# Normalising the next input on ScalarE with a scale and an offset per row, in place of VectorE

**Profiler page.** One profiled execution on the slowest core, in us unless ns is written; L12 is line 12 of the kernel. 1 busy time (PEld: TensorE's weight loads), 2 busy tenths in 40 slices (PEclk: granted clock), 3 DMA queues, 4 the chain that ended last, 5 costly groups with the idle time before them and its releaser, 6 DMA issues. The chain is left out here.

```text
span 2946.8 us, 61334 instructions
## 1 busy us (share of the span) xinstructions
PE 2793.5 (95%) x23617; PEld 1987.4 (67%) x23617; DVE 2522.0 (86%) x4174; ACT 1558.7 (53%) x3741; POOL 1404.5 (48%) x1537
## 2 busy tenths in 40 slices
PE   7999999999589999999999999998899999999998
PEld 5777777776355555555555555554788888888887
DVE  7888888887599999999999999996887887887886
ACT  6787777777244545454454545454344343443443
POOL 2443444443267777777777777776022221222222
PEclk9999999999799999999999999999999999999999
DMA  3111111110111111111111111115978788887882
GB/s 116 48 36 52 52 36 48 56 32 25 45 44 46 49 48 45 49 48 48 44 46 48 35 48 45 45 36 162 229 184 200 177 198 189 187 199 173 201 201 64
DMA packets 111266, 267.57 MB, mean 91 GB/s; under 512 B 18176, under 2 KB 63872, under 8 KB 94592
## 3 DMA queue, kind: packets, MB, share of 16 engines
q1 hardware_dynamic: 110976, 263.66, 35.3%
HBM read 211.16 MB, written 35.65 MB: 84 GB/s over the span
## 5 line engine op out<-in xcount | busy, mean ns | idle before, releaser
L111 PE MATMUL b_shared<-expert_weights,b_srcT 128*128 128x512 f16 (+1 forms) x3264 | 740.6, 376 | 40.8 <-DVE b_mixed L1104 27.1
L111 PE MATMUL c_acc<-output_weights,c_scaled 128*128 128x256 f16 x4096 | 680.1, 273 | 0.0
L111 PEld LDWEIGHTS b_shared<-expert_weights,b_srcT 128*128 128x128 f16 x3264 | 305.5, 98 | 396.6 <-DVE b_mixed L1104 47.6
L111 PE MATMUL c_acc<-expert_weights,c_scaled 128*128 128x256 f16 x2048 | 560.3, 274 | 4.7 <-DVE c_scaled L1656 4.7
L1768 ACT CAST c_scaled<-c_gated 128x1024 f16<-128x1024 f32 x256 | 259.1, 1012 | 500.3 <-DVE c_gated L1649 287.2
L1261 ACT ACTIVATE b_probs<-b_pair,b_neg_max 128x256 f32<-128x256 f32 x512 | 239.8, 478 | 481.2 <-DVE b_neg_max L1111 481.2
L317 POOL TENSOR_SCALAR a_probs<-a_probs,a_inv_sum 128x256 f32<-128x256 f32 x512 | 256.4, 519 | 438.5 <-DVE a_inv_sum L380 438.5
L937 POOL TENSOR_TENSOR b_partial<-b_mixed 128x512 f32<-128x512 f32 x256 | 351.2, 1372 | 196.3 <-DVE b_mixed L1104 187.5
L111 PEld LDWEIGHTS c_acc<-output_weights,c_scaled 128*128 128x128 f16 x4096 | 402.1, 98 | 49.5 <-issue 0.5
L1656 DVE TENSOR_TENSOR c_scaled<-c_gated,c_scaled 128x1024 f16<-128x1024 f32 x256 | 312.3, 1220 | 99.7 <-ACT c_scaled L1768 95.3
L1104 DVE TENSOR_TENSOR b_mixed<-b_shared,b_gate 128x512 f32<-128x512 f32 x512 | 347.8, 680 | 7.7 <-PE b_shared L111 7.5
(11 more groups left out here) (139 smaller groups left out, 5064.4 us busy)
## 6 DMA issues: line engine op xcount, KB each, us to landing
expert_weights<-gateT_scratch SPq DMA_DIRECT2D x256, 512.0 KB, 11.7
b_crossed<-b_plain SPq DMA_DIRECT2D x512, 32.0 KB, 1.9
headsT_scratch<-b_headsT SPq DMA_DIRECT2D x64, 256.0 KB, 2.7
expert_weights<-headsT_scratch SPq DMA_DIRECT2D x32, 512.0 KB, 11.9
a_raw_next<-in_b_weights SPq DMA_DIRECT2D x16, 656.0 KB, 3.9
b_raw_next<-in_c_wo SPq DMA_DIRECT2D x16, 512.0 KB, 4.5
a_x_in<-in_x SPq DMA_DIRECT2D x16, 256.0 KB, 3.0
a_ctx_raw<-in_ctxT SPq DMA_DIRECT2D x16, 256.0 KB, 4.2
```

The source lines that it names most:

```text
L111: mm = nc.tensor.matmul(out, lhs(a), rhs(b), start=(first and n == 0), stop=(last and n == len(PASSES) - 1))
```

**Starting point.**

- time, median of 3 runs: 2948.11 us (2943.24 to 2948.66)
- the profiled execution: its time, and the span of its trace: 2948.55 us, 2946.8 us
- mean granted TensorE clock: 0.987
- busy: PE, DVE, ACT, POOL: 95%, 86%, 53%, 48% of the span

**Reference program.**

```python
def _layernorm(x, axis=-1, eps=1e-05):
    m = jnp.mean(x, axis=axis, keepdims=True)
    v = jnp.var(x, axis=axis, keepdims=True)
    return (x - m) / jnp.sqrt(v + eps)

x = x + jnp.tanh(g_xattn[0]) * _L0_xattn_ref(_layernorm(x), ctx_1024, ...)
x = x + jnp.tanh(g_ffn[0]) * _L0_ffn_ref(_layernorm(x), ...)      # the change is in this _layernorm

def _moe_attn(x, Wq, Wk, Wv, Wo, Wsel_v, Wsel_o):                 # inside _L0_ffn_ref, ahead of its FFN
    q = _rope(jnp.einsum('bsd,hdp->bhsp', x, Wq))
    k = _rope(jnp.einsum('bsd,hdp->bhsp', x, Wk))
    gv = _gate(x, Wsel_v)                                         # sigmoid, top 2 of 8 experts
    v = jnp.einsum('bsd,bhse,hedp->bhsp', x, gv, Wv)
    att = jax.nn.softmax(jnp.einsum('bhsp,bhtp->bhst', q, k) / np.sqrt(P), axis=-1)
    o = jnp.einsum('bhst,bhtp->bhsp', att, v)
    go = _gate(x, Wsel_o)
    return jnp.einsum('bhsp,bhse,hepd->bsd', o, go, Wo)
```

**Patch.** ScalarE normalises each input with one activation per 128 rows, `scale * x + shift`, where the scale is the reciprocal deviation and the shift is minus the mean times it. GpSimd makes the shift with two more instructions behind the reciprocal deviation. The two VectorE instructions per input go. ScalarE does it in step 1 of an input where VectorE did it in step 0, and the store of the normalised rows goes from step 1 to step 2. At the start of the phase VectorE's list loses the normalising of inputs 0 and 1, and ScalarE's gets it, for input 1 behind the exponents of pair 0.

```diff
--- before.py
+++ after.py
@@ -723,7 +723,7 @@
         next_low = sb("next_low", [P, CC], F16)
         stats = sb("stats", [P, ST, 6])
         moments = sb("moments", [P, ST, 2])
-        rstd = sb("rstd", [P, ST])
+        rstd, shift = sb("rstd", [P, ST]), sb("shift", [P, ST])
         src = sb("src", [P, 2, ST, D])
         srcT = sb("srcT", [P, 2, 2, DC, S], F16)
         cos_sb, sin_sb = sb("cos", [P, 2 * S]), sb("sin", [P, 2 * S])
@@ -754,7 +754,7 @@
 
         x_loaded, rope_loaded = [sem("x_loaded0"), sem("x_loaded1")], sem("rope_loaded")
         stats_done, rstd_done, norm_done = sem("stats_done"), sem("rstd_done"), sem("norm_done")
-        rstd_ready, v_halved, dve_chain = sem("rstd_ready"), sem("v_halved"), sem("dve_chain")
+        rstd_ready, shift_done, v_halved, dve_chain = sem("rstd_ready"), sem("shift_done"), sem("v_halved"), sem("dve_chain")
         copied, crossed_loaded = sem("copied"), [sem("crossed_loaded0"), sem("crossed_loaded1")]
         crossed_cleared, crossed_scaled = sem("crossed_cleared"), sem("crossed_scaled")
         rotated, qk_high, qk_split = sem("rotated"), sem("qk_high"), sem("qk_split")
@@ -889,7 +889,7 @@
             for i in range(B):
                 store_heads_at = {2: 0, 4: 2, 6: 4}
                 for s in range(PAIRS):
-                    if (i == 0 and s == 7) or (s == 1 and 0 < i < B - 2):
+                    if (i == 0 and s == 7) or (s == 2 and 0 < i < B - 2):
                         store_src(i + 2)
                     ahead = [n for n in ((2,) if PAIRS * i + s == 1 else (i + 3,) if s == 3 else ()) if n < B]
                     for n in ahead:
@@ -925,9 +925,15 @@
             def rstd_of(i):
 
                 pool.wait_ge(stats_done, i + 1)
+                if i > 0:
+                    pool.wait_ge(norm_done, i)
                 nc.gpsimd.tensor_scalar(rstd[:], moments[:, :, 1], EPS, None, ALU.add).then_inc(rstd_ready, 1)
                 pool.wait_ge(rstd_ready, i + 1)
                 nc.gpsimd.tensor_tensor(rstd[:], rstd[:], t.minus_half[:, 0:ST], ALU.pow).then_inc(rstd_done, 1)
+                pool.wait_ge(rstd_done, i + 1)
+                nc.gpsimd.tensor_tensor(shift[:], moments[:, :, 0], rstd[:], ALU.mult).then_inc(shift_done, 1)
+                pool.wait_ge(shift_done, 2 * i + 1)
+                nc.gpsimd.tensor_scalar(shift[:], shift[:], -1.0, None, ALU.mult).then_inc(shift_done, 1)
 
             def sum_halves(g, k):
 
@@ -1003,13 +1009,6 @@
                 for st in range(ST):
                     last_ = nc.vector.bn_aggr(moments[:, st, :], stats[:, st, :])
                 last_.then_inc(stats_done, 1)
-
-            def normalise(i):
-                dve.wait_ge(rstd_done, i + 1)
-                for st in range(ST):
-                    last_ = nc.vector.tensor_scalar(src[:, i % 2, st, :], src[:, i % 2, st, :], moments[:, st, 0:1],
-                                                    rstd[:, st:st + 1], ALU.subtract, ALU.mult)
-                last_.then_inc(norm_done, 1)
 
             def make_gates(i, kinds, steps):
 
@@ -1130,15 +1129,12 @@
                 low_part(nc, next_low[:], raw_next[:], next_high[:, i, :], WS).then_inc(next_done, 1)
 
             moments_of(0)
-            normalise(0)
             x_low(0)
             moments_of(1)
             dve.wait_ge(rope_loaded, 32)
             along(0)
             along(1)
-            make_gates(0, (0,), range(0, 3))
-            normalise(1)
-            make_gates(0, (0,), range(3, 5))
+            make_gates(0, (0,), range(0, 5))
             across(0)
             make_gates(0, (0,), range(5, 7))
             qk_low(0)
@@ -1172,15 +1168,11 @@
                 if place < 2:
                     return
                 if s == 0:
-                    if 0 < i < B - 2:
-                        normalise(i + 2)
                     next_low_part(i)
                 if s in GATES_AT and more:
                     make_gates(i + 1, (0, 1), GATES_AT[s])
                 if g == 4:
                     moments_of(2)
-                if g == 6:
-                    normalise(2)
                 if s == 7 and i + 3 < B:
                     moments_of(i + 3)
 
@@ -1214,6 +1206,15 @@
             act.sem_inc(pv_done, 2)
             act.sem_inc(heads_read, 1)
 
+            def normalise(i):
+
+                act.wait_ge(x_loaded[i % 2], 16 * (i // 2) + 16)
+                act.wait_ge(shift_done, 2 * i + 2)
+                for st in range(ST):
+                    last_ = nc.scalar.activation(src[:, i % 2, st, :], src[:, i % 2, st, :], ACT.Identity,
+                                                 bias=shift[:, st:st + 1], scale=rstd[:, st:st + 1])
+                last_.then_inc(norm_done, 1)
+
             def x_high(i):
                 b = wait_done(act, "xT", i, 0, 0)
                 nc.scalar.copy(x_parts(i % 2)[HI], shared[b][:]).then_inc(jobs_high, 1)
@@ -1290,6 +1291,7 @@
                 act.wait_ge(next_loaded, 16 * i + 16)
                 nc.scalar.activation(next_high[:, i, :], raw_next[:], ACT.Copy, scale=WS).then_inc(next_rounded, 1)
 
+            normalise(0)
             x_high(0)
             copy_qk(0)
             read_gate_logits(0)
@@ -1299,6 +1301,7 @@
             copy_qk(3)
             for k in range(2):
                 exponent(0, k)
+            normalise(1)
             qk_high_part(1)
             x_high(1)
             qk_high_part(2)
@@ -1318,6 +1321,10 @@
                     qk_high_part(g + 3)
                 if s == 7 and i + 1 < B:
                     round_next(i + 1)
+                if s == 1 and 0 < i < B - 2:
+                    normalise(i + 2)
+                if g == 6:
+                    normalise(2)
                 for name in extra_jobs(g):
                     read_extra(*name)
                 read_heads(g)
```

**Forecast.** The prediction took TensorE to set the time, with VectorE reaching it only through waits for product banks. 7 us less in steady steps and 1.5 to 2 us more at the start gave about 5 us less: 2943 us, range 2932 to 2954.

**Effect.** Run time stayed within half a per cent, down by 0.38%.

The changed kernel takes 2936.19 us (2932.89 to 2938.78) against 2947.47 us for the kernel before beside it: a ratio of 0.9962, 95% interval 0.995 to 0.9974, so 11.3 us less. The span of its profiled execution is 2936.1 us, 10.7 us less than before.

What follows compares the result with a forecast made beforehand.

Steps and rivals of the forecast that it cites:

- its sum of 5 us: Whole kernel: 7 us less in the steady steps, 1.5 to 2 us more at the start, about 5 us less.
- a gain beyond 0.2%: Whole kernel: faster by over 0.2% with chance 0.42; within 0.2% also 0.42, slower 0.16.
- VectorE's 2.69 us are not won in full: Steady steps: ScalarE's cast lets VectorE start the probabilities' low part at most 0.77 us earlier; the rest becomes idle time.
- 0.3 to 0.75 us per input, 4 to 10 us: Gate steps that follow: TensorE gains what it would have waited for a late bank, over 13 inputs.
- GpSimd and ScalarE have room: Same step: GpSimd's 1.42 us fits its 1.87 us wait; ScalarE's tiles, about 0.8 us, roughly fill 0.75 us idle.
- The rival that GpSimd's rows would make VectorE late: Steady steps: delayed scaled crossed rows make VectorE read banks later, 0.6 us per input, about 2957 us; slower had 0.16.
- the start of the stage, taken as 1.5 to 2 us more: Stage start: a one-time loss of 1.5 to 2 us, set against the steady gain.
- the longer chain of input 0: Stage start: the first input waits for the two added GpSimd instructions, about 1.5 us, once.

**Why the prediction was right in the steady steps and wrong at the start.**

The time went from 2947.47 to 2936.19 us (ratio 0.9962, 0.995 to 0.9974). The prediction, 2943 us with a range of 2932 to 2954, held it in its range, but its sum of 5 us was less than half of the 11.3 us, and it gave a gain beyond 0.2% the same chance as no change. That the time lies in the range is owed to the range's width as well.

**Main cause of the gain.** About 8 of the 11 us come from inputs 2 to 13, whose stretch fell from 948.89 to 940.83 us. Before, VectorE's two normalising instructions took 2.69 us per input, not for their own work but because GpSimd began a 1.27 us sum 0.07 us ahead of them, and another behind it. VectorE was then late for the low part of the turned probabilities, the lateness went through its list, and TensorE, waiting for a product bank, lost 0.21 us in one step and 0.43 us in another. That the cause is this meeting with GpSimd, and not that the work left VectorE, is shown by three kernels: with the normalising left on VectorE, and only two small GpSimd instructions put ahead of the sum, it took 0.73 us and the same stretch 940.94 us; left on VectorE in a form with an accumulator, 1.0 us and 940.89 us; and two instructions of the same shape added on VectorE to the changed kernel took 0.73 us and left it at 940.99 us. The rest comes from the start of the stage, less 1.8 us in the last input that are not put down to the change. The intervals of the times are too wide to tell 8 us from 11; this split is read from one trace of each kernel.

**Right: VectorE's 2.69 us are not won in full.** The prediction said that ScalarE's cast lets VectorE begin the low part at most 0.77 us earlier, and that the rest becomes idle time. Measured: 0.73 us earlier (2.91 to 2.18 us behind the turning), and 2.2 us more idle time per input. Four statistics instructions, 1.41 us, added to the changed kernel on VectorE vanished in it (940.80 us); seven, 2.39 us, did not (953.98 us).

**Right: 0.3 to 0.75 us per input, 4 to 10 us.** It was 0.67 us per input in inputs 2 to 13 (8.06 / 12), and 8.4 us with input 1.

**Right in effect: GpSimd and ScalarE have room.** The two GpSimd instructions, put at 0.71 us each, took 0.84 and 0.23; the two ScalarE tiles, put at 0.8 us, took 1.10. Both came out of idle time: the waits of 1.87 and 0.75 us behind them were 0.98 and 0.37 us afterwards. The rival that GpSimd's rows would make VectorE late did not come: VectorE's waits for those rows were 21.1 us in 1000 us before and 22.4 us after.

**Wrong: the start of the stage, taken as 1.5 to 2 us more.** The prediction counted only the longer chain of input 0. That term is there, at 0.89 us: TensorE's first instruction of the stage begins at 753.97 in place of 753.08 us. The step that failed is that it did not look at VectorE's list at the start, where the normalising of input 1 stood 4.82 us waiting for GpSimd, which in turn waited for transfers, with ready work behind it. Taking it out of that list brought the first turning of probabilities 2.74 us earlier in all, and input 1's step 0 came 4.24 us earlier: a gain of about 4 us in place of the loss of 1.5 to 2. In the kernel before, with only that instruction moved down VectorE's own list, the first turning came 3.32 us earlier, every later period of the stage stayed within 0.1 us, and the time was 2943.61 us (ratio 0.9984, 0.9975 to 0.9993): no other engine is needed for it. Why the lead grew from 2.74 to 4.24 us in input 0 was not settled: with the same start and two or four instructions added on VectorE, which cost no time, the lead at step 0 of input 1 was 3.50 and 5.61 us.

**Not seen: why the two instructions took 2.69 us.** The same trace showed two such instructions taking 0.73 us at the start of the stage (at 768.76 us), where GpSimd was idle. The prediction took 2.69 us as the price of the work. It did not harm the sum, but it hid that two small instructions on GpSimd alone would have won the steady part as well, though with 0.07 us to spare: VectorE's next instruction, the low part of the next weights, then met the sum and took 2.29 us in place of 1.21.

**What to carry to other kernels.**

When one instruction takes several times as long as its twin elsewhere in the trace, look at what the other engine begins at the same moment, before moving the work to a third engine: here an order or a form was enough. Time taken from the busy engine was worth here only as much as the next thing it waited for let through, so measure from the releasing event (here the turning, 2.91 to 2.18 us) and not by the length removed. In the start of a stage, read each engine's list for an instruction that waits while ready work stands behind it: here moving it won about 3 us and lengthened no later period by over 0.1 us.

**What the runs showed of the hardware.**

Two VectorE tensor-scalar instructions of 128x256 float32 in SBUF took 2.69 us when GpSimd's sum began 0.07 us ahead of them, and 0.73 us when the sum began 0.52 us behind them (the sum then took 1.34 us in place of 1.27); the form with an accumulator took 0.54 + 0.08 us a tile both beside the same sum and with GpSimd idle. The Trainium skill, "SBUF — State Buffer", section "Who interferes with whom", states that issue order decides which of the two engines blocks, and that tensor_scalar in the form that also writes its accumulator does not take the pair of ports shared with GpSimd. This case's traces agree on both: 2.69 against 0.73 us for the order, 0.54 us for the form.

The subtraction of the next weights on VectorE, which reads two tensors in SBUF, went from 1.21 to 2.29 us when GpSimd's sum had begun 0.12 us ahead of it, in the kernel before with only the two small GpSimd instructions added; GpSimd's second sum there took 2.13 us in place of 1.27. The wait had moved from one instruction to the next, and the low part of the probabilities still began 2.17 us behind the turning.
